# Transposing the adjacency signs by DMA instead of by TensorE, with the pieces of a unit placed anew

### Which function is being tuned?

```python
h = relu(layernorm(x))
allowed = (adj > 0) | (swapaxes(adj, 1, 2) > 0) | eye
q, k, v = heads(h @ Wqkv.T + bqkv)
scores = einsum('bhqd,bhkd->bhqk', q * scale, k)
attn = softmax(where(allowed, scores, -inf))
a = einsum('bhqk,bhkd->bhqd', attn, v) @ Wo.T + bo
y = layernorm(h + a) * ln1_g + ln1_b
z = layernorm(y + relu(y @ W1.T + b1) @ W2.T + b2) * ln2_g + ln2_b
out = x + z
```

### Which lines change?

The eight transposes of a piece on TensorE, with their PSUM bank, go. In their place SyncE issues one transposing DMA from `cols_sign` (bf16, laid out by key tile) to a new SBUF tile `cols_turned`, and VectorE's mask instruction reads that tile. Sign waits for the landing of the transposing DMA before, where it waited for TensorE. `rden` loses its own buffer and lies in `v_stage`, with two waits for it. The five tables are set anew (three of them are shown), M pieces are gone from TensorE's, and eight `turn` pieces are in SyncE's. The loop ahead of the first unit does the same for the first eight pieces.

```diff
-ACT_AT = {"T0": (0, 0), "T1": (0, 1), "z_eps": (1, 0), "Q0": (1, 1), "sign0": (1, 1), "copy1": (2, 0), "zn01": (2, 1),
-          "Q1": (3, 1), "zn23": (3, 1), "high_Q": (4, 0), "K0": (4, 1), "sign1": (5, 1), "sq_Q": (6, 1), "K1": (8, 1),
-          "y_eps": (8, 1), "V0": (9, 1), "sign2": (9, 1), "n1_01": (10, 0), "n1_23": (10, 1), "V1": (11, 1),
-          "high_K": (11, 1), "B0": (12, 0), "B1": (12, 0), "C0": (13, 1), "sign3": (13, 1), "sq_K": (14, 1),
-          "C1": (15, 1), "C2": (16, 1), "C3": (17, 1), "sign4": (17, 1), "copy0": (18, 0), "C4": (19, 1),
-          "C5": (20, 1), "x_eps": (20, 1), "C6": (21, 1), "sign5": (21, 1), "C7": (23, 1), "sign6": (25, 1),
-          "h01": (26, 1), "h23": (28, 1), "sign7": (29, 1)}
...
-DVE_AT = {"zs3": (0, 0), "z_agg": (0, 1), "M0": (2, 1), "turn1": (3, 0), "recip1": (3, 1), "scale1": (4, 0),
-          "y0": (5, 1), "st01": (6, 0), "M1": (6, 1), "y1": (7, 0), "st23": (7, 1), "y_agg": (8, 0), "M2": (10, 1),
-          "M3": (14, 1), "xs01": (15, 1), "xs23": (16, 1), "M4": (18, 1), "turn0": (19, 0), "recip0": (19, 1),
-          "scale0": (20, 0), "x_agg": (20, 1), "M5": (22, 1), "N": (24, 1), "D0": (25, 1), "zs0": (26, 0),
-          "M6": (26, 1), "D1": (27, 1), "zs1": (28, 0), "D2": (29, 1), "zs2": (30, 0), "M7": (30, 1), "D3": (31, 1)}
...
-SP_AT = {"rows0": 0, "q1": 0, "k1_0": 0, "cols1": 2, "k1_1": 2, "rows1": 3, "k1_2": 4, "k1_3": 5, "cols2": 6,
-         "out": 6, "Q": 7, "rows2": 7, "vg1": 8, "hres": 10, "cols3": 10, "rows3": 11, "V": 12, "K": 13, "x": 13,
-         "cols4": 14, "rows4": 15, "q0": 16, "k0_0": 16, "cols5": 18, "k0_1": 18, "rows5": 19, "y": 20, "k0_2": 21,
-         "cols6": 22, "rows6": 23, "xres": 23, "k0_3": 24, "cols7": 26, "rows7": 27, "vg0": 28, "cols0": 30}
...
-START_PIECES = ("T0", "T1", "Q0", "Q1", "K0", "K1", "V0", "V1", "N", "Ma", "Mb")
+ACT_AT = {"T0": (0, 0), "T1": (0, 1), "z_eps": (1, 0), "sign0": (1, 1), "copy1": (2, 0), "Q0": (2, 1),
+          "zn01": (2, 1), "zn23": (3, 1), "Q1": (3, 1), "K0": (4, 0), "sign1": (4, 1), "high_Q": (5, 1),
+          "sq_Q": (7, 1), "K1": (8, 0), "sign2": (8, 1), "y_eps": (9, 0), "V0": (9, 1), "n1_01": (10, 0),
+          "n1_23": (11, 0), "high_K": (11, 0), "V1": (11, 1), "B0": (12, 0), "B1": (12, 0), "sign3": (13, 0),
+          "C0": (13, 1), "sq_K": (14, 1), "C1": (16, 0), "sign4": (16, 1), "C2": (17, 0), "C3": (17, 1),
+          "copy0": (18, 0), "C4": (19, 1), "C5": (20, 0), "sign5": (20, 1), "x_eps": (21, 1), "C6": (22, 1),
+          "C7": (23, 1), "sign6": (25, 1), "h01": (26, 1), "h23": (28, 1), "sign7": (29, 1)}
...
+DVE_AT = {"zs3": (0, 0), "z_agg": (0, 1), "turn1": (2, 1), "M0": (2, 1), "recip1": (3, 1), "scale1": (4, 0),
+          "y0": (5, 1), "st01": (5, 1), "y1": (6, 1), "M1": (6, 1), "st23": (7, 1), "y_agg": (8, 0), "M2": (11, 0),
+          "M3": (14, 1), "xs01": (15, 1), "xs23": (17, 1), "turn0": (18, 0), "M4": (19, 0), "recip0": (19, 1),
+          "x_agg": (20, 0), "scale0": (20, 1), "M5": (22, 1), "N": (24, 1), "D0": (25, 0), "M6": (26, 1),
+          "zs0": (28, 0), "D1": (29, 0), "zs1": (29, 1), "D2": (30, 0), "M7": (30, 1), "D3": (31, 0), "zs2": (31, 0)}
...
+SP_AT = {"rows0": 0, "q1": 0, "k1_0": 0, "k1_1": 1, "turn0": 2, "cols1": 3, "k1_2": 4, "k1_3": 4, "rows1": 5,
+         "turn1": 6, "cols2": 6, "out": 6, "vg1": 7, "Q": 7, "rows2": 8, "turn2": 10, "hres": 10, "cols3": 11,
+         "rows3": 11, "K": 13, "turn3": 13, "x": 13, "cols4": 13, "rows4": 13, "V": 15, "q0": 15, "turn4": 16,
+         "k0_0": 16, "cols5": 18, "k0_1": 19, "y": 19, "rows5": 19, "cols6": 21, "turn5": 22, "k0_2": 22,
+         "k0_3": 23, "rows6": 23, "xres": 23, "turn6": 26, "cols7": 26, "vg0": 27, "rows7": 28, "turn7": 28,
+         "cols0": 31}
...
             return self.prep is not None
-        if tag[0] == "M":
-            return self.mask is not None
         return self.post is not None
...
         ctxT = sb("ctxT", [P, G, T], F32)
-        rden = sb("rden", [P, T], F32)
         r16 = sb("r16", [P, T // DH], F32)
...
         adj_cols = sb("adj_cols", [P, TJ, PK * P], I32)
-        cols_sign = sb("cols_sign", [P, TJ, PK * P], BF16)
+        cols_sign = sb("cols_sign", [P, PK, TJ, P], BF16)
+        cols_turned = sb("cols_turned", [P, PK * TJ, P], BF16)
...
+
+        rden = v_stage[:].rearrange("p j d -> p (j d)")[:, 0:T]
         x_res = yT_flat.rearrange("p (j d) -> p j d", d=D)
...
+            def turn_cols(k, p):
+                sp.wait_ge(cols_signed, k * PIECES + p + 1)
+                wait(sp, mask_made, k * PIECES + p)
+                sp.dma_start(cols_turned[:], cols_sign[:].rearrange("p k j c -> p (k j c)"), transpose=True) \
+                    .then_inc(turn_landed, 16)
+
...
                     load_rows(0, 2 * c)
+                turn_cols(0, 2 * c)
                 store_qk(c, 0)
...
                 load_rows(0, 2 * c + 1)
+                turn_cols(0, 2 * c + 1)
                 store_residual(c)
...
                                 load_cols(u.mask + 1, 0)
+                        elif tag[:4] == "turn" and u.mask is not None:
+                            turn_cols(u.mask, int(tag[4]))
                         elif tag[:4] == "rows" and u.mask is not None:
...
         def _(pe):
-            def mask_transposes(k, p):
-                use = mask_bank(k, p)
-                use.wait_free(pe)
-                pe.wait_ge(cols_signed, k * PIECES + p + 1)
-                tile = use.turned().rearrange("p (k t) -> p k t", t=T)
-                for k in range(PK):
-                    for j in range(TJ):
-                        mm = pe.transpose(tile[:, k, j * P:(j + 1) * P], cols_sign[:, j, k * P:(k + 1) * P],
-                                          ident16[:])
-                mm.then_inc(use.filled, 1)
-
...
         def _(act):
+            signs = cols_sign[:].rearrange("p k j c -> p j k c")
+            cols = adj_cols[:].rearrange("p j (k c) -> p j k c", c=P)
+
...
                 act.wait_ge(cols_loaded, 16 * (k * PIECES + p + 1))
-                if k or p:
-                    (mask_bank(k, p - 1) if p else mask_bank(k - 1, PIECES - 1)).wait_filled(act)
-                act.activation(cols_sign[:], adj_cols[:], ACT.Sign).then_inc(cols_signed, 1)
+                wait(act, turn_landed, 16 * (k * PIECES + p))
+                act.activation(signs, cols, ACT.Sign).then_inc(cols_signed, 1)
...
                         act.wait_ge(v_stored, 16 * (c - TJ + 1))
+                        act.wait_ge(ctx_scaled, G * (c - TJ))
                     use.wait_filled(act)
...
             def mask_piece(k, p):
-                use = mask_bank(k, p)
-                use.wait_filled(dve)
+                dve.wait_ge(turn_landed, 16 * (k * PIECES + p + 1))
                 if p // 2 == k % QT:
...
                 dve.scalar_tensor_tensor(out=dst, in0=adj_rows[:].rearrange("p k t -> p (k t)"), scalar=0.0,
-                                         in1=use.turned(), op0=ALU.is_gt, op1=ALU.max).then_inc(use.drained, 1)
-                dve.wait_ge(use.drained, use.uses_before + 1)
-                dve.sem_inc(mask_made, 1)
+                                         in1=cols_turned[:].rearrange("p k c -> p (k c)"), op0=ALU.is_gt,
+                                         op1=ALU.max).then_inc(mask_made, 1)
...
-                dve.transpose(rden[:], den_ps[:]).then_inc(den_turned, 1)
+                if k % G == 0 and k // G + TJ < CHUNKS:
+                    dve.wait_ge(v_stored, 16 * (k // G + 2))
+                dve.transpose(rden, den_ps[:]).then_inc(den_turned, 1)
...
-                dve.reciprocal(r16[:], rden[:].rearrange("p (c r) -> p c r", r=DH)[:, :, 0]).then_inc(den_inverted, 1)
+                dve.reciprocal(r16[:], rden.rearrange("p (c r) -> p c r", r=DH)[:, :, 0]).then_inc(den_inverted, 1)
...
-                dve.transpose(rden[:], r16[:].rearrange("p (c r) -> p c r", r=1).to_broadcast([P, T // DH, DH])) \
+                dve.transpose(rden, r16[:].rearrange("p (c r) -> p c r", r=1).to_broadcast([P, T // DH, DH])) \
...
-                dve.tensor_tensor(ctxT[:, k % G, :], ctxT[:, k % G, :], rden[:], ALU.mult).then_inc(ctx_scaled, 1)
+                dve.tensor_tensor(ctxT[:, k % G, :], ctxT[:, k % G, :], rden, ALU.mult).then_inc(ctx_scaled, 1)
```

More of the change, by code:

```diff
@@ L38 @@
 PK = 2
-PE_AT = {"T0": (0, 0), "T1": (0, 0), "Q0a": (1, 0), "Q0b": (1, 1), "Q1a": (2, 0), "M0": (2, 0), "Q1b": (3, 0),
[9 rows of a table removed]
-ACT_AT = {"T0": (0, 0), "T1": (0, 1), "z_eps": (1, 0), "Q0": (1, 1), "sign0": (1, 1), "copy1": (2, 0), "zn01": (2, 1),
[6 rows of a table removed]
-DVE_AT = {"zs3": (0, 0), "z_agg": (0, 1), "M0": (2, 1), "turn1": (3, 0), "recip1": (3, 1), "scale1": (4, 0),
[4 rows of a table removed]
[L73 to L76, removed]
-SP_AT = {"rows0": 0, "q1": 0, "k1_0": 0, "cols1": 2, "k1_1": 2, "rows1": 3, "k1_2": 4, "k1_3": 5, "cols2": 6,
[3 rows of a table removed]
-START_PIECES = ("T0", "T1", "Q0", "Q1", "K0", "K1", "V0", "V1", "N", "Ma", "Mb")
```

(36 more changed lines are left out.)

### Where does the old version spend its time?

One profiled execution on the slowest core, in us unless ns is written; L12 is line 12 of the kernel. 1 busy time (PEld: TensorE's weight loads), 2 busy tenths in 40 slices (PEclk: granted clock), 3 DMA queues, 4 the chain that ended last, 5 costly groups with the idle time before them and its releaser, 6 DMA issues.

```text
span 4283.3 us, 61599 instructions
## 1 busy us (share of the span) xinstructions
PE 4052.2 (95%) x23684; PEld 1647.6 (38%) x23684; DVE 3195.5 (75%) x3572; ACT 2982.0 (70%) x3650; POOL 3138.6 (73%) x1609
## 2 busy tenths in 40 slices
PE   5789999999999999999999999999999999999996
PEld 2224343344343344343344343344343344333333
DVE  1587777777777777777777777777777777777773
ACT  3676777777767777777777777777777777666662
POOL 2577777777777787777877777777777777777774
PEclk7899999999999999999999999999999999999998
DMA  6733355333544335343453345533355433532300
GB/s 182 217 111 103 114 148 157 119 117 101 156 134 123 118 123 158 104 128 121 134 165 103 106 122 148 153 119 109 104 153 148 124 118 104 158 93 85 94 24 16
DMA packets 441929, 525.99 MB, mean 123 GB/s; under 512 B 22304, under 2 KB 352032, under 8 KB 441632
## 3 DMA queue, kind: packets, MB, share of 16 engines
q1 hardware_dynamic: 441632, 522.02, 40.9%
HBM read 404.50 MB, written 117.44 MB: 122 GB/s over the span
## 4 chain that ended last, share of the span: by engine, by line
PE 68%; DVE 15%; ACT 7%; issue 7%; DMA 1%; POOL 1%; SPq 0%; DVEq 0%; POOLq 0%; ACTq 0%
PE slot L705 17%; PE ctx_ps L732 15%; PE bank L772 9%; DVE probs L1101 8%; PE den_ps L715 8%; PE bank L763 7%; ACT slot L1007 4%; PE bank L672 4%; PE bank L746 3%; PE bank L652 3%; DVE ctxT L1119 2%; DVE mask L1083 2%; PE bank L680 2%; ACT yT L952 1%; DVE rden L1107 1%
## 5 line engine op out<-in xcount | busy, mean ns | idle before, releaser
L1101 DVE TENSOR_TENSOR probs<-slot,mask 128x1024 f32<-128x1024 f32 x2048 | 2478.4, 1219 | 902.6 <-ACT slot L1007 683.6
L1386 POOL TENSOR_TENSOR pairs<-probs 128x1024 f32<-128x1024 f32 x1024 | 2405.8, 2369 | 936.0 <-DVE probs L1101 935.9
L1007 ACT ACTIVATE slot<-slot 128x1024 f32<-128x1024 f32 x2048 | 2063.3, 1009 | 1084.3 <-PE slot L705 1075.0
L705 PE MATMUL slot<-q_stack,k_stack 128*128 128x512 f16 x4096 | 1232.5, 383 | 100.6 <-DVE probs L1101 99.3
L732 PE MATMUL ctx_ps<-probs,v_sb 128*32 128x512 f32 x8192 | 1080.4, 599 | 0.0
L705 PEld LDWEIGHTS slot<-q_stack,k_stack 128*128 128x128 f16 x4096 | 295.1, 97 | 1257.9 <-DVE probs L1101 833.9
L715 PE MATMUL den_ps<-pairs,ones 128*32 128x512 f32 x4096 | 547.8, 607 | 1.5 <-POOL pairs L1386 1.5
L772 PE MATMUL bank<-w_sb,mlp 128*128 128x256 f32 x2048 | 528.0, 381 | 7.8 <-DVE z L1161 7.8
L763 PE MATMUL bank<-yT,w_sb 128*128 128x512 f32 x1024 | 527.7, 599 | 1.0 <-ACT yT L952 1.0
L732 PEld LDWEIGHTS ctx_ps<-probs,v_sb 128*32 128x32 f32 x8192 | 214.2, 109 | 585.1 <-issue 542.0
L772 PEld LDWEIGHTS bank<-w_sb,mlp 128*128 128x128 f32 x2048 | 384.4, 190 | 121.0 <-DVE z L1161 21.2
(11 more groups left out here) (94 smaller groups left out, 2308.9 us busy)
## 6 DMA issues: line engine op xcount, KB each, us to landing
adj_cols<-in_adj SPq DMA_DIRECT2D x256, 512.0 KB, 3.4
adj_rows<-in_adj SPq DMA_DIRECT2D x256, 512.0 KB, 4.2
qk_dram<-mlp SPq DMA_DIRECT2D x64, 512.0 KB, 4.3
q_stack<-qk_dram SPq DMA_DIRECT2D x256, 128.0 KB, 4.3
k_stack<-qk_dram SPq DMA_DIRECT2D x56, 512.0 KB, 7.1
y<-h_dram SPq DMA_DIRECT2D x32, 512.0 KB, 5.1
yT<-in_x SPq DMA_DIRECT2D x32, 512.0 KB, 5.2
out<-z SPq DMA_DIRECT2D x32, 512.0 KB, 4.0
```

The source lines that it names most:

```text
L705: mm = pe.matmul(slots[half][:, e, :], k_stack[:, h, kt * P:(kt + 1) * P], q_stack[:, h, :], start=True, stop=True)
L1007: act.activation(slots[half][:], slots[half][:], ACT.Exp, scale=EXP_SCALE) \
L1101: dve.tensor_tensor(probs[:, s % PR, 2 * half:2 * half + 2, :], slots[half][:], mask[:, at:at + 1, :].to_broadcast([P, 2, T]), ALU.mult).t ...
L1386: gp.tensor_tensor(pairs[:, m % 2, heads], probs[:, a, heads], probs[:, a + 1, heads], ALU.add) \
```

### What were the times without the change?

| | before |
|---|---|
| time, median of 3 (us) | 4278.96 (4277.2 to 4280.43) |
| the profiled execution (us) | 4285.11 |
| its span (us) | 4283.3 |
| mean granted clock of TensorE, of full speed | 0.986 |
| TensorE busy (us) | 4052.2 |
| VectorE busy (us) | 3195.5 |
| ScalarE busy (us) | 2982.0 |
| GpSimd busy (us) | 3138.6 |
| moved by DMA (MB) | 525.99 |

### Faster or slower?

Faster: a run takes 1.0% less time than it did.

| | before | after |
|---|---|---|
| time, median of 4 (us) | 4278.22 (4277.2 to 4280.43) | 4234.47 (4229.56 to 4235.96) |
| the profiled execution (us) | 4285.11 | 4229.56 |
| its span (us) | 4283.3 | 4227.8 |
| mean granted clock of TensorE | 0.986 | 0.986 |
| moved by DMA (MB) | 525.99 | 592.87 |

The ratio is 0.9895, with a 95% interval of 0.9878 to 0.9912: the change makes the kernel 1.05% faster, 43.8 us.

A forecast was written before the change was run, and what follows sets the result against it. It took TensorE to bound the steady part and summed 4279 - 128 (transposes removed) + 45 (VectorE's waits for landings), about 4196 us. It predicted 4195 us, range 4120 to 4330, with faster at 0.64.

The forecast's parts named there:

- Bound by TensorE, with some 128 us to save: TensorE, steady part: busy 95% of the span; removing the sign transposes (line 652) saves the chain's 3%, about 128 us.
- The mask and Sign instructions keep their shapes, so I leave VectorE and ScalarE as they are: VectorE's mask and ScalarE's Sign instructions: shapes unchanged, so no change in time was put on either engine.
- A PSUM bank given back, a small further gain: TensorE's loads no longer wait for a bank the mask instruction drains, some 20 us a group; small further gains possible.
- A landing of 3 to 6 us for a transposing DMA: Each of the 256 added transposing DMAs of 256 KB was estimated at 3 to 6 us; no row had their price.
- The strongest way to the other side: Transposing DMAs take 9 us or more; VectorE stands up to 480 us; if half shows, the kernel ends near 4390 us.
- Waits for landings of about 45 us in three pieces of each unit: VectorE waits 1 to 2 us each in pieces 0, 6 and 7, partly hidden by TensorE's backlog: about 45 us.
- New places counted as nothing: The new places of other work in the kernel's schedule were given no gain or cost.

### Why was the prediction right in its direction and too large in its gain?

**The main cause.** The kernel is faster because TensorE no longer makes the transposes: with seven of the eight left out and everything else of the kernel before kept, it took 62.7 us less. The gain is only 43.8 us because the mask instruction on VectorE now has both inputs in SBUF and is held up while a GpSimd instruction that reads SBUF is in flight (1564 ns on average, 1211 ns before). In the kernel with one transpose of eight, moving only this input from PSUM to SBUF cost 106.1 us. In the changed kernel the price is about 40 us. With GpSimd's pair additions replaced by fills, which read nothing, the changed kernel takes 4139.24 us and the one before 4223.97 us, 84.7 us apart. The fills gain 95.2 us in the changed kernel and 54.9 us in the one before, so 40.3 us of the 84.7 us is lost when GpSimd reads, which leaves 44.4 us, the measured gain within the noise. These numbers come from the same four times, so their sum had to fit, but not how it parts. The 40.3 us is rough: the fills also ended VectorE's waits for GpSimd, 195.6 us before and 80.5 us in the changed kernel, which relieved the kernel before more, so the price is more likely above 40 us than below.

**Bound by TensorE, with some 128 us to save: the direction held, the size did not.** The share of the chain that stood on the transposes, 3% of the span, was taken as the saving. With seven of eight transposes left out and everything else kept, the kernel took 4215.3 us: 62.7 us instead of 112 us. The chain then ran over TensorE for 59% instead of 68%, and over ScalarE for 13% instead of 7%. So with the places of before, the loop through ScalarE and VectorE seems to take over part of the freed time; the shares say so, no run tests it.

**"The mask and Sign instructions keep their shapes, so I leave VectorE and ScalarE as they are": this is the step that failed.** The shape stayed, the place of an input did not. The mask instruction went from 1211 to 1564 ns, up to 3344 ns. Where it started behind a pair addition of GpSimd it took 2.12 us, elsewhere 1.23 us; with the pair additions replaced by fills it took 1215 ns. The kernel before had the sign of it: its context scaling, 512 elements from two SBUF inputs, took 1638 ns on average, longer than the mask's 1024 elements with one in PSUM:

```profile
L1119 DVE TENSOR_TENSOR ctxT<-ctxT,rden 128x512 f32<-128x512 f32 x64 | 104.8, 1638 | 0.0
```

**A PSUM bank given back, a small further gain: seen in the waits, its worth not measured.** In the kernel before, TensorE's weight loads waited 21.6 us and 17.8 us in two groups for the mask instruction to drain a bank. In the changed kernel nothing waits for the mask instruction's bank.

**A landing of 3 to 6 us for a transposing DMA: right, at the lower end.** The median is 3.1 us with the queue at 51.7%. The strongest way to the other side, landings of 9 us or more, did not come: between 400 and 4000 us the longest took 6.1 us.

**Waits for landings of about 45 us in three pieces of each unit: wrong in kind.** VectorE waited 32.2 us, but 28.3 us of it in the first 400 us, outside the steady part where the term was meant to apply. With the new places one step was enough for a landing: 3.9 us of waits, all in one of the three pieces. The term's number was near and hid that the real cost was another.

**New places counted as nothing: wrong.** With the DMAs and the old places the kernel took 4340.8 us, slower than before, and the new places are worth 106.3 us beside the DMAs. With fills in place of the pair additions they are worth 53.6 us, half of it. So the other half, 52.7 us, hangs on the pair additions, though the mask instruction is stretched as much with the new places (400.4 us in all) as with the old ones (381.5 us). VectorE's waits for pair additions to end fell from 150.6 to 80.5 us, and the mean granted clock of TensorE was 0.986 instead of 0.978; whether these are that half stays open. What the new places give with the transposes left on TensorE was not run. The forecast was near the truth because it supposed a schedule that hides the landings, and it never priced the schedule that would not.

So the sum of 83 us of gain had one term too large (128 us), one that priced the wrong thing (45 us), and two missing that are opposite in sign: the second SBUF input, and what the places win back. The errors were of both signs and in part cancelled, so that the time came within 40 us of the forecast is luck in part. That the 84.7 us measured with fills lies beside the forecast of 83 us is luck too.

### What carries over to other kernels?

When a change moves an operand between PSUM and SBUF, the instruction that reads it has changed, even with its shape kept: look at what GpSimd does at that moment, and at the mean and the slowest of the instruction's records, since the median here did not move (1210 and 1217 ns). A share of the chain is not yet a saving: here seven eighths of 128 us were 112 us, and removing that work brought 62.7 us. Ask which loop takes over. Work moved from an engine to a DMA needs its places set for the landing, and the two are one change: here the DMAs with the old places made the kernel 1.45% slower, and with the new places 1.05% faster.

### What did the runs show of the hardware?

- The mask instruction with two SBUF inputs (1024 elements, 1.22 us at the median) ended 1.08 to 1.14 us after the end of the GpSimd addition behind which it started, in all 96 cases; the longest took 3.34 us. Beside GpSimd fills, which read nothing, it took 1215 ns on average. With its second input in PSUM it took 1210 ns at the median and 1222 ns at most, though 107 of 256 started behind an addition.
- It goes both ways: 42 additions on GpSimd that started while such a mask instruction was in flight took 3.30 us on average, the others 2.36 us.
- The comparison of one int32 input with a constant into uint8, 1024 elements, took 685 ns at the median. It was held up by GpSimd too, up to 2806 ns, and where it started behind an addition it ended 0.55 to 0.61 us after that addition's end. The Trainium skill ("VectorE: DVE Perf Modes", section "Mode 2×_2P — use both read ports for one tensor") states that an instruction with a single source may read it through both read ports, with two results a cycle. By that rule, the trace agrees with the shorter time (685 ns for 1024 elements, 1217 ns for the two-input one). That the use of both ports is also why GpSimd held it up is argued and not tested.
- A transposing DMA of 128 x 1024 bf16 from SBUF to SBUF kept SyncE's queue 1.23 us and landed in 3.1 us (both medians) and added 1056 packets; 256 of them raised the queue's share from 40.9% to 51.7%. The Trainium skill ("VectorE: DVE Perf Modes", section "The three transpose paths") has 1309 ns for a 128 x 128 block by DMA; eight blocks in one DMA took 3.1 us here, less than eight times that.
